# Four row-maximum subtractions, each fed from its own 32-partition group, in an attention and channel-mix kernel

**Profile.** How to read it: one execution, slowest core, us unless ns; L and a number is a source line. 1 busy time by engine, 2 the same in 40 slices (tenths; PEclk the granted TensorE clock), 3 DMA queues, 4 the chain that set the end, 5 groups by cost and what they waited for, 6 DMA issues and landing times.

```text
span 128.5 us, 2320 instructions
## 1 busy us (share of the span) xinstructions
PE 113.9 (89%) x718; PEld 92.0 (72%) x718; DVE 99.8 (78%) x328; ACT 83.6 (65%) x166; POOL 57.4 (45%) x121
## 2 busy tenths in 40 slices
PE   5899899989999999499977999499977999999980
PEld 4647659867888788469756788469756788696860
DVE  5868725984998599949998599949995499499791
ACT  3354797369786974779547974779547928643560
POOL 4522044704670865439280865439380357035330
PEclk9999999999999999999999999999999999999999
DMA  3750795000000020000200020000200200002005
GB/s 97 219 135 3 268 298 136 0 0 0 0 3 0 5 82 3 0 3 11 76 0 0 0 82 0 0 5 7 75 0 3 82 8 0 0 0 82 0 5 163
DMA packets 9964, 5.93 MB, mean 46 GB/s; under 512 B 848, under 2 KB 9696, under 8 KB 9952
## 3 DMA queue, kind: packets, MB, share of 16 engines
q1 hardware_dynamic: 9936, 5.78, 15.6%
q10 hardware_dynamic: 16, 0.00, 0.0%
HBM read 3.68 MB, written 2.11 MB: 45 GB/s over the span
## 4 chain that ended last, share of the span: by engine, by line
PE 54%; DVE 33%; issue 6%; POOL 2%; DMA 2%; ACT 1%; DVEq 0%; POOLq 0%
PE pv L747 17%; DVE scores L552 9%; PE scores L727 7%; DVE xrT L491 6%; PE bank_c L618 6%; PE bank_a L738 5%; DVE xs L590 5%; DVE st L448 4%; PE pv L616 4%; PE bank_c L616 3%; PE scores L692 2%; PE scores L698 2%; PE scores L697 2%; POOL rstd L244 2%; DMA xs<-in_L_attn_x_dram 2%
## 5 line engine op out<-in xcount | busy, mean ns | idle before, releaser
L317 ACT ACTIVATE xn<-xs,sh,rstd 128x128 f32<-128x128 f32 x56 | 23.9, 497 | 13.3 <-POOL sh L255 13.3
L747 PEld LDWEIGHTS pv<-ftok,pT 128*128 128x128 f32 x256 | 29.8, 191 | 3.3 <-issue 3.3
L747 PE MATMUL pv<-ftok,pT 128*128 128x129 f32 x256 | 29.9, 274 | 0.0
L552 DVE CUSTOM_DVE_ANT_0 scores<-scores,bias 128x512 f32<-128x512 f32 x32 | 21.3, 717 | 1.0 <-PE scores L698 0.7
L250 POOL TENSOR_SCALAR ve<-mv 128x2 f32<-128x2 f32 (+1 forms) x21 | 4.1, 193 | 38.7 <-DVE mv L454 38.2
L332 ACT ACTIVATE pT<-scores 128x512 f32<-128x512 f32 x32 | 17.0, 592 | 2.8 <-PE scores L727 2.8
L253 POOL TENSOR_TENSOR rstd<-ve,neg_half 128x2 f32<-128x2 f32 (+1 forms) x21 | 16.9, 806 | 1.8
L448 DVE BATCH_NORM_STATS2 st<-xs 128x6 f32<-128x128 f32 x64 | 14.8, 282 | 1.5 <-DMA xs<-in_L_attn_x_dram 0.9
L692 PE MATMUL scores<-fT_hi 128*128 128x512 f32 x32 | 15.3, 479 | 0.0
L485 DVE TENSOR_TENSOR dT<-h2T 128x512 f32<-128x512 f32 (+1 forms) x9 | 5.7, 633 | 11.6 <-ACT h2T L323 11.5
L305 POOL TENSOR_TENSOR fT_lo<-fT,fT_hi 128x512 fp32r<-128x512 f32 x7 | 9.7, 1390 | 7.1 <-ACT fT_hi L328 7.1
(11 more groups left out here) (103 smaller groups left out, 213.3 us busy)
## 6 DMA issues: line engine op xcount, KB each, us to landing
xs<-in_L_attn_x_dram SPq DMA_DIRECT2D x7, 256.0 KB, 5.8
out_dram<-ys SPq DMA_DIRECT2D x7, 256.0 KB, 2.3
gates<-gate_dram SPq DMA_DIRECT2D x1, 896.0 KB, 4.9
xs<-in_L_attn_x_dram SPq DMA_DIRECT2D x2, 128.0 KB, 2.2
wm<-in_L_wmod_dram SPq DMA_DIRECT2D x1, 256.0 KB, 3.2
out_dram<-ys SPq DMA_DIRECT2D x2, 128.0 KB, 2.2
wm<-in_L_wmod_dram SPq DMA_DIRECT2D x1, 128.0 KB, 2.3
wa<-in_L_attn_W_dram SPq DMA_DIRECT2D x1, 64.0 KB, 2.7
```

The costliest lines, as they stand in the source:

```text
L317: ins = act.activation(dst[:, j], xs[:, b, j], ACT.Identity, scale=rs[:, j:j + 1], bias=sh[:, j:j + 1])
L552: dve.tensor_tensor_reduce(E[i][:], E[i][:], bias[:, (NT - 1 - i) * P:(NT - 1 - i) * P + S], 1.0, LOWEST, ALU.add, ALU.max, mx[:, i:i + 1] ...
L747: mm = pe.matmul(O[h][:, j * (D + 1):(j + 1) * (D + 1)], pT[:, k, blk(2 * h + j)], ftok[:, k], start=(k == 0 and j == 0), stop=(k == NT - ...
```

**Timings so far.**

| what | us |
|---|---|
| median of 3 runs | 131.03 |
| lowest, highest | 130.45, 135.82 |
| span of the profiled execution | 128.5 |
| TensorE matmul busy | 113.9 (89%) |
| VectorE busy | 99.8 (78%) |
| ScalarE busy | 83.6 (65%) |
| GpSimd busy | 57.4 (45%) |

**Reference program.**

```python
h = _layernorm(x) * (1 + ca) + sa                  # x: (8, 512, 128), float32
f = h @ W + b
e = jnp.einsum('bsd,btd->bst', f, f)               # scores, 512 x 512 for each batch
e = e + distance_bias(S)[None, :, :]               # clip(|s - t|, 0, 10) * 0.01
a = jax.nn.softmax(e, axis=-1)
x = x + ga * jnp.einsum('bst,btd->bsd', a, f)
h = _layernorm(x) * (1 + cb) + sb
# h_prev: h moved on by one token
xr = mu_r * h + (1 - mu_r) * h_prev
xk = mu_k * h + (1 - mu_k) * h_prev
x = x + gb * sigmoid(xr @ W_r) * (square(relu(xk @ W_k)) @ W_v)
```

**Change tried.** The two parts of the negated maximum are written four times, into columns 0, 1, 32, 33, 64, 65, 96 and 97 of a zeroed stationary operand. The transposes then take 98 columns instead of 2, and their results lie on partitions 0 to 97 of O[0], two rows of values at 0, 32, 64 and 96 and zeros between. ScalarE copies 98 partitions instead of 2. Each of the four additions takes its two rows, and two rows of the ones, from another group: bank i from partitions 32i and 32i + 1.

```diff
+    Q = P // NT
+    ROWS = (NT - 1) * Q + 2
...
-        ones_r = sb("ones_r", [2, P], F32R)
+        ones_r = sb("ones_r", [P, P], F32R)
...
-        mx = sb("mx", [P, NT])
-        nmx = sb("nmx", [P, NT, 2], F32R)
-        nmx_row = sb("nmx_row", [2, S], F32R)
+        mx = sb("mx", [P, NT, 1])
+        nmx = sb("nmx", [P, NT, NT, Q], F32R)
+        nmx_row = sb("nmx_row", [P, S], F32R)
...
-                    act.copy(nmx_row[:], O[0][0:2, :]).then_inc(act_nmx, 1)
+                    act.copy(nmx_row[0:ROWS], O[0][0:ROWS, :]).then_inc(act_nmx, 1)
...
+            dve.memset(nmx[:].bitcast(F32), 0.0).then_inc(dve_const, 1)
...
-                    dve.tensor_scalar(nmx[:, :, 0], mx[:], -1.0, None, ALU.mult).then_inc(dve_nmx_hi, 1)
+                    each_mx = mx[:].to_broadcast([P, NT, NT])
+                    dve.tensor_scalar(nmx[:, :, :, 0], each_mx, -1.0, None, ALU.mult).then_inc(dve_nmx_hi, 1)
                     dve.wait_ge(dve_nmx_hi, t + 1)
-                    dve.scalar_tensor_tensor(nmx[:, :, 1], mx[:], -1.0, nmx[:, :, 0].bitcast(F32), ALU.mult,
+                    dve.scalar_tensor_tensor(nmx[:, :, :, 1], each_mx, -1.0, nmx[:, :, :, 0].bitcast(F32), ALU.mult,
                                              ALU.subtract).then_inc(dve_nmx, 1)
...
-                    each_block(range(NT), lambda j: O[0][0:2, blk(j)].bitcast(F32R), lambda j: nmx[:, j],
+                    each_block(range(NT), lambda j: O[0][0:ROWS, blk(j)].bitcast(F32R),
+                               lambda j: nmx[:, j].rearrange("p n q -> p (n q)")[:, 0:ROWS],
                                ident_r[:], pe_nmx, True)
...
                     for i in range(NT):
-                        pe.matmul(E[i][:], ones_r[:], nmx_row[:], start=False, stop=True,
+                        rows = slice(i * Q, i * Q + 2)
+                        pe.matmul(E[i][:], ones_r[rows], nmx_row[rows], start=False, stop=True,
                                   skip_group_check=True).then_inc(pe_shift, 1)
```

More of the change, by code:

```diff
@@ L552, in _ @@
                         dve.tensor_tensor_reduce(E[i][:], E[i][:], bias[:, (NT - 1 - i) * P:(NT - 1 - i) * P + S],
-                                                 1.0, LOWEST, ALU.add, ALU.max, mx[:, i:i + 1]).then_inc(dve_max, 1)
+                                                 1.0, LOWEST, ALU.add, ALU.max, mx[:, i]).then_inc(dve_max, 1)
                     dve.wait_ge(dve_max, NT * (t + 1))
                     at_least(dve, pe_nmx, t)
-                    dve.tensor_scalar(nmx[:, :, 0], mx[:], -1.0, None, ALU.mult).then_inc(dve_nmx_hi, 1)
+                    each_mx = mx[:].to_broadcast([P, NT, NT])
+                    dve.tensor_scalar(nmx[:, :, :, 0], each_mx, -1.0, None, ALU.mult).then_inc(dve_nmx_hi, 1)
                     dve.wait_ge(dve_nmx_hi, t + 1)
-                    dve.scalar_tensor_tensor(nmx[:, :, 1], mx[:], -1.0, nmx[:, :, 0].bitcast(F32), ALU.mult,
+                    dve.scalar_tensor_tensor(nmx[:, :, :, 1], each_mx, -1.0, nmx[:, :, :, 0].bitcast(F32), ALU.mult,
                                              ALU.subtract).then_inc(dve_nmx, 1)
```

**Outcome.** Change in run time: -1.1%.

| | before | changed |
|---|---|---|
| median of 20 runs each, us | 132.05 | 129.99 |
| lowest, highest, us | 130.42, 135.82 | 129.11, 131.57 |
| ratio, 95% interval | 1 | 0.9894 (0.9858 to 0.9930) |
| span of the profiled execution, us | 128.5 | 128.4 |
| TensorE matmul busy, us | 113.9 | 111.4 |

The change makes the kernel about 1.1% faster. The ratio leaves out runs more than 1.5% above the fastest of the same kernel (7 of the kernel before, 2 of the changed one), and is therefore nearer to 1 than the quotient of the medians. A second comparison, of 12 runs with 18 of the kernel before, gave 0.9938 (0.9890 to 0.9985), with medians of 130.23 us for 132.27.

What follows compares the result with a forecast made beforehand. The prediction took TensorE's program order and VectorE to hold the end between them mid-kernel. Added cost of about 1.4 us over eight batches, less 0.6 us gained, made it 0.8 us slower: 131.8 us, range 129.4 to 133.0 us.

Steps and rivals of the forecast that it cites:

- A subtraction stage that ends sooner only makes that idle time longer: Before the channel mix's transposes: TensorE already idles 0.37 us awaiting VectorE's gated product, so faster subtractions gain nearly nothing.
- The condition: At the four subtractions: if matmuls on separate partition groups run side by side, up to three of four subtractions' 1.12 us go.
- The gain in the steady batches: Steady batches: nearly nothing gained, since the channel mix's transposes were taken to wait for the gated product anyway.
- the whole 0.7 us: At the four subtractions: TensorE time that side-by-side matmuls would remove in each batch, about 0.7 us.
- the strongest case to the other side: If the gated product does not bind: 0.7 us less 0.18 us a batch, 126.8 us; over 2% faster given 0.07.
- The gain in the first two and the last batches: In these batches, which have no wait for the gated product: 0.2 us each allowed, 0.6 us in all.
- The cost: Before the gated product: 0.15 us for wider transposes, 0.03 us for VectorE; 0.18 us a batch, about 1.4 us over eight.
- The first exponential came no sooner: ScalarE after the subtractions: the first exponential needs only the first subtraction, which is no shorter, so no gain there.

**Why the prediction was wrong.**

The prediction was a kernel 0.8 us slower, 131.8 us, by 1.4 us of cost less 0.6 us of gain. The kernel became 1.1% faster, because by the profiles the gain was 2.4 us and not 0.6 us, and the cost 1.1 us. The main cause of the measured outcome: before, the last of the four serial subtractions held back the next work on TensorE, the channel mix's transposes, by 0.27 us in each middle batch; on separate partition groups the four run together, in 0.51 us for 1.20 us, and the transposes start as soon as VectorE's gated product is done. With this alone, and nothing of what the change adds, a middle batch fell from 14.49 us to 14.24 us.

The parts, from the maxima's transposes in each batch to those in the next, one profile for each kernel; the third column is the kernel before with only the subtractions on separate groups:

| stretch, us | before | changed | groups alone | gain | cost |
|---|---|---|---|---|---|
| first to second batch | 11.57 | 11.24 | 11.12 | 0.45 | 0.12 |
| second to third | 12.17 | 11.94 | 11.82 | 0.35 | 0.12 |
| four middle ones together | 57.96 | 57.55 | 56.97 | 0.99 | 0.58 |
| seventh to eighth | 12.76 | 12.62 | 12.48 | 0.28 | 0.14 |
| eighth to its first row update | 5.47 | 5.32 | 5.18 | 0.29 | 0.14 |
| sum | 99.93 | 98.67 | 97.57 | 2.36 | 1.10 |

Gain is before less groups alone, cost is changed less groups alone. From the 0.8 us slower that was forecast to the 1.26 us faster that the sums give it is 2.06 us: 1.27 us of it is gain in the steady batches, 0.49 us is gain in the first two and the last, and 0.30 us is smaller cost. Point by point:

- **"A subtraction stage that ends sooner only makes that idle time longer": this step failed.** It took the profile's label at its word: 0.37 us of idle time before the transposes' weight load, released by VectorE's gated product. But the gated product ran from 69.94 to 70.63 us and the weight load came at 70.95 us, 0.32 us later. Now that the subtractions are out of the way, the load follows the product's end after 0.05 us. A matmul of the same shape added behind the four in the kernel before moved the load by 0.24 us, and a middle batch to 14.73 us, where a wait for the product would have swallowed it. The chain of waits of the kernel before had it right: it went from the subtractions straight into the channel mix's transposes, with no VectorE piece between them, and the prediction let the label overrule it:

```profile
69.90 1.12 PE scores L727 x4
71.02 0.59 PE bank_c L616 x4
```

- **The condition, matmuls on separate partition groups running side by side, held.** Four matmuls within 0.51 us, one lasting 0.496 us. With the changed operands but all four on the same two rows they took 1.19 us. In the changed kernel the four start 3 to 4 ns apart. This is as the Trainium skill has it (TensorE: Matmul & The Clock Gate, Part 3, Measured speedup vs the span model): one matmul's duration plus about 4 ns for each further tile, which with the 0.496 us measured here is an estimate of 0.51 us, and the trace agrees. The measured speedup of 3.07 that the same section of the Trainium skill gives for four matmuls with 32 contraction rows is not reached: here, with two rows, it is 1.20 / 0.51 = 2.4. The serial four already overlapped, starting 0.34, 0.23 and 0.24 us apart; whether that is the whole difference no run here shows.
- **The gain in the steady batches was put at nothing; it was 0.25 us in each of the four middle ones and 0.28 us in the seventh**, and not the whole 0.7 us either: after 0.27 us the gated product binds, and that part of the prediction's reasoning now holds. So the strongest case to the other side, 126.8 us, did not come about.
- **The gain in the first two and the last batches was put at 0.6 us in all; it was 1.09 us** (0.45 + 0.35 + 0.29). With the groups alone TensorE's next matmuls came 0.68, 0.43 and 0.49 us after the first subtraction there, for 1.12 to 1.13 us before. In the first batch they then waited for ScalarE's hT. Not all of what TensorE gained lasted to the end of the stretch, and what took the rest was not traced.
- **The cost was right in kind and a little too large.** It was put at 0.18 us a batch (0.15 us for 98 stationary columns, 0.03 us for VectorE) and measured at 0.12 to 0.15 us: about 0.10 us from the transposes to the gated product and 0.05 us in the two small VectorE operations, 1.10 us over the kernel for the 1.4 us forecast. The four transposes became 0.08 us longer, not 0.15 us. The two rows that this was read from differ in more than their columns: the 0.60 us one transposes float32 blocks (ident), the 0.40 us one float32r values (ident_r), and no run separates the two effects. ScalarE's copy took 0.01 us more (0.575 to 0.585 us).
- **The first exponential came no sooner, as said**: 0.59 us after the first subtraction in both kernels.

**What to carry to other kernels.**

Before an idle time that the trace puts down to an engine is taken as slack, compare the end of the named work with the start of the waiting work: where 0.3 us lie between them, something else was last, here the unfinished instruction ahead of it on the same engine. When a view of single waits and the chain of waits disagree, price the change both ways and give both a chance. Where several matmuls with few contraction rows follow each other, try giving each its own group of 32 partitions: here four took 0.51 us for 1.20 us. The operands can be brought there by the transpose that writes them anyway, here for 0.12 to 0.15 us a batch against 0.25 us or more won.

**What the runs showed of the hardware that was not expected.**

The first subtraction of a batch did not get longer when the four ran together. In the profile's modelled durations the first of each four took 0.49 us in both kernels, and the three behind it 0.38 to 0.40 us before and 0.49 to 0.50 us now; the medians of all 32 (0.392 and 0.496 us) hide that. So the first exponential did not come later.

The transposes' time grew far less than their number of stationary columns: four of them took 0.40 us with 2 columns and 0.48 us with 98.

The granted clock of the first two batches differed between runs. In the profile of the kernel with a fifth matmul behind the four it fell to 0.50 (the 1.2 GHz level) at 19 to 21 us, while in the profile of the kernel before it stayed at 1.00 (2.4 GHz). TensorE was busy for 3.19 us of the four microseconds from 15 to 19 us in the first and for 3.33 us in the second; the windows hold different work, since the first batch's transposes began at 16.54 us in the one and at 15.44 us in the other. The program alone does not decide it: four of the six runs with the fifth matmul had a mean clock of 0.997 to 1.000 and took 132.1 to 132.8 us, and the two at 0.975 took 136.6 and 136.7 us. Stretches of the kernel with the fifth matmul (window, its length, busy us of PE, PEld, DVE, ACT and POOL, then the granted clock, DMA share and GB/s), and then the same windows of the kernel before:

```profile
15.00:16.00 1.00, 0.96 (x8) 0.68 (x6) 0.99 (x4) 0.56 (x3) 0.00 (x0) 1.00 1.00 337
16.00:17.00 1.00, 0.46 (x7) 0.49 (x8) 0.94 (x4) 0.49 (x2) 0.00 (x0) 1.00 0.86 281
17.00:18.00 1.00, 0.77 (x6) 0.48 (x5) 1.00 (x8) 1.00 (x2) 0.00 (x0) 1.00 1.08 322
18.00:19.00 1.00, 1.00 (x5) 0.50 (x3) 0.06 (x1) 1.00 (x3) 0.62 (x3) 0.90 1.17 329
19.00:21.00 2.00, 2.00 (x4) 0.93 (x4) 0.00 (x0) 1.21 (x3) 0.98 (x2) 0.50 1.11 269
```

```profile
15.00:16.00 1.00, 0.56 (x7) 0.59 (x8) 0.97 (x4) 0.50 (x2) 0.00 (x0) 1.00 1.00 337
16.00:17.00 1.00, 0.77 (x5) 0.49 (x4) 0.96 (x8) 1.00 (x2) 0.00 (x0) 1.00 0.85 252
17.00:18.00 1.00, 1.00 (x4) 0.51 (x4) 0.00 (x0) 1.00 (x3) 0.71 (x3) 1.00 1.05 304
18.00:19.00 1.00, 1.00 (x6) 0.60 (x5) 0.00 (x0) 1.00 (x4) 0.88 (x2) 1.00 1.16 338
19.00:21.00 2.00, 2.00 (x20) 2.00 (x20) 0.39 (x2) 2.00 (x6) 0.67 (x1) 1.00 0.99 241
```

In the second comparison the kernel before ran with a mean clock of 0.987 or less in 8 of 18 runs (with a span of 131.3 us or more in each), the changed kernel in none of 12. Whether that is an effect of the change or of chance was not isolated. It is no part of the ratio above.
